# State space stage: normalization, SiLU and residual of two tiles at once on 128 partitions, variance matmul in another PSUM bank, convolution one step earlier

### Which function is being tuned?

```python
def _mamba(u, ...):                      # u: (L, 64), per image chain L = all pixels
    xh, z = split(u @ in_proj_w.T)       # 128 channels each
    xc = silu(conv_b + sum(xp[k:k + L] * conv_w[:, k] for k in range(4)))
    dt, Bm, Cm = split(xc @ x_proj_w.T)  # rank 4, 16 states, 16 states
    delta = softplus(dt @ dt_proj_w.T + dt_proj_b)
    h = h * exp(delta * A) + (delta * xc) * B      # scan over L, 16 states
    y = (h @ C + xc * D) * silu(z)

y = y @ out_proj_w.T
p = y @ proj_w.T + proj_b
mu = jnp.mean(p, axis=-1, keepdims=True)
var = jnp.mean(jnp.square(p - mu), axis=-1, keepdims=True)
p = (p - mu) * jax.lax.rsqrt(var + LN_EPS) * ln_g + ln_b
p = jax.nn.silu(p)
out = p + x
```

### What was edited?

The end of a tile (`post`) is computed for two tiles together. Each tile still has its own gate (`yb`, now two buffers) and its own copy of the residual, which goes into its half of a buffer of 128 partitions. At step 5 behind the second tile of a pair two matmuls project both halves into `pbank`; Square, the variance matmul (with a block-diagonal matrix of 128 x 128), Ln, Exp, the quotient, SiLU and the residual's addition then work on 128 partitions, once for two tiles. The variance goes to `ubank`, between the last copy of B's rests (step 10) and the next rows of x (step 13), which wait for Ln to have read it. Ln and Exp move from step 11 to step 13, the quotient from step 12 to step 15, both behind the second tile. The two convolution matmuls of a tile and the gate's matmul move from step 0 to step 15 of the tile ahead. The loop is unrolled over four tiles instead of two. Left out below: constants in their doubled shapes, first values of buffers, and loops that change only their indices.

```diff
@@ -919,14 +919,14 @@
         wdl = sb("wdl", [P, P])
         wg = sb("wg", [64, 64])
         wf = sb("wf", [P, 64])
-        pbc = sb("pbc", [64, 1])
+        pbc = sb("pbc", [P, 1])
         aexp = sb("aexp", [P, S])
         a = sb("a", [P, S])
         zw = [sb(f"zw{i}", [P, 3, C]) for i in range(2)]
         upw = [sb(f"upw{i}", [P, 4 * P]) for i in range(2)]
 
         u2 = [sb(f"u2{i}", [P, TB + 4]) for i in range(2)]
-        ures = [sb(f"ures{i}", [64, TB]) for i in range(2)]
+        ures = [sb(f"ures{i}", [P, TB]) for i in range(2)]
         xc = [sb(f"xc{i}", [P, TB]) for i in range(2)]
         sz = [sb(f"sz{i}", [P, TB]) for i in range(2)]
         dl = [sb(f"dl{i}", [P, TB]) for i in range(2)]
@@ -943,14 +943,12 @@
         lv = e1
         cv = ed
         l2 = e1
-        yb = sb("yb", [P, TB])
+        yb = [sb(f"yb{i}", [P, TB]) for i in range(2)]
         sl = sb("sl", [P, TB])
-        sq = sl[0:64, :]
-        lnr = sl[64:128, :]
-        rs = sb("rs", [64, TB])
-        qn = sb("qn", [64, TB])
-        so = sb("so", [64, TB])
-        ot = [sb(f"ot{i}", [64, TB]) for i in range(2)]
+        rs = sb("rs", [P, TB])
+        qn = sb("qn", [P, TB])
+        so = qn
+        ot = [sb(f"ot{i}", [P, TB]) for i in range(2)]
         h = sb("h", [P, S, TB])
         da = sb("da", [P, 8, TB])
         cc = [sb(f"cc{i}", [P, S + NB, TB]) for i in range(2)]
...
             with sp.Fori(0, B) as b:
-                with sp.Fori(0, PAIRS) as i:
-                    for s in range(2):
-                        g = b * TPI + i * 2 + s
-                        spread(g + 2, s, b * PAIRS + i + 2, False)
+                with sp.Fori(0, PAIRS // 2) as i:
+                    for u in range(4):
+                        s, pp = u % 2, u // 2
+                        g, pair = b * TPI + i * 4 + u, b * PAIRS + i * 2 + pp
+                        spread(g + 2, s, pair + 2, False)
 
                         sp.wait_ge(u_mm, g + 3)
-                        load(g + 4, i * 2 + s + 4, s)
-
-                        sp.wait_ge(add_done, g + 2)
-                        sp.dma_start(out[b, :, bass.ds((i * 2 + s) * TB, TB)], ot[s][:, :])\
-                          .then_inc(out_dma[s], 16)
-            for s in range(2):
-                sp.wait_ge(out_dma[s], 16 * (TILES // 2 + s))
+                        load(g + 4, i * 4 + u + 4, s)
+
+                        if s == 1:
+                            sp.wait_ge(add_done, pair + 2)
+                            for half in range(2):
+                                sp.dma_start(out[b, :, bass.ds((i * 4 + pp * 2 + half) * TB, TB)],
...
@@ -1098,17 +1099,17 @@
                     pool.wait_ge(xc_done, tau + 1)
                     pool.tensor_tensor(du[par][:, :], dl[par][:, :], xc[par][:, :], ALU.mult).then_inc(du_done, 1)
 
-            def post(n, g, s, k):
-                if n == 4:
-                    residual(g, 1 - s, k)
-
-            def residual(g, par, k):
-
-                pool.wait_ge(so_done, g + 1)
-                pool.wait_ge(ures_done, g)
-
-                pool.wait_ge(out_dma[par], k * 16)
-                pool.tensor_tensor(ot[par][:, :], so[:, :], ures[par][:, :], ALU.add).then_inc(add_done, 1)
+            def post(n, s, pair, pp, k):
+                if n == 4 and s == 0:
+                    residual(pair, 1 - pp, k)
+
+            def residual(pair, q, k):
+
+                pool.wait_ge(so_done, pair + 1)
+                pool.wait_ge(ures_done, pair * 2)
+
+                pool.wait_ge(out_dma[q], k * 32)
+                pool.tensor_tensor(ot[q][:, :], so[:, :], ures[q][:, :], ALU.add).then_inc(add_done, 1)
 
             def inputs(k, g, par, count, first):
 
...
@@ -1176,17 +1179,19 @@
                         dve.wait_ge(du_done, tau - 1)
                     dve.tensor_tensor(dl[par][:, :], l2[:, :], vbank[:, :], ALU.add).then_inc(dl_done, 1)
 
-            def post(n, g, s):
+            def post(n, g, s, pair):
                 if n == 3:
                     dve.wait_ge(sum_mm, (g + 1) * S)
-                    dve.wait_ge(pc_mm, g)
+                    dve.wait_ge(pc_mm, pair)
                     dve.wait_ge(sz_done, g + 1)
-                    dve.tensor_tensor(yb[:, :], ybank[:, :], sz[s][:, :], ALU.mult).then_inc(yb_done, 1)
-                if n == 12:
-                    dve.wait_ge(rs_done, g + 1)
-                    dve.wait_ge(so_done, g + 1)
-                    dve.scalar_tensor_tensor(qn[:, :], pbank[0:64, :], pbc[:, :], rs[:, :], ALU.add,
-                                             ALU.mult).then_inc(qn_done, 1)
+                    dve.tensor_tensor(yb[s][:, :], ybank[:, :], sz[s][:, :], ALU.mult).then_inc(yb_done, 1)
+
+            def quotient(pair):
+
+                dve.wait_ge(rs_done, pair + 1)
+                dve.wait_ge(add_done, pair)
+                dve.scalar_tensor_tensor(qn[:, :], pbank[:, :], pbc[:, :], rs[:, :], ALU.add,
+                                         ALU.mult).then_inc(qn_done, 1)
 
             def inputs(n, g, par):
 
...
@@ -1226,25 +1231,29 @@
                 step(n, 0, 0, True)
                 prep(n, 1, 1, True)
             with dve.Fori(0, B) as b:
-                with dve.Fori(0, PAIRS) as i:
-                    for s in range(2):
-                        g = b * TPI + i * 2 + s
+                with dve.Fori(0, PAIRS // 2) as i:
+                    for u in range(4):
+                        s, pp = u % 2, u // 2
+                        g, pair = b * TPI + i * 4 + u, b * PAIRS + i * 2 + pp
                         for n in range(K, S):
 
                             step(n, g, s, True)
+                            if n == S - 1 and s == 0:
+                                quotient(pair)
                         for n in range(K):
                             step(n, g + 1, 1 - s, False)
-                            post(n, g, s)
+                            post(n, g, s, pair)
                             prep(n, g + 2, s, False)
+            quotient(TILES // 2)
 
         @block.scalar
         def _(act):
...
@@ -1271,8 +1280,8 @@
                         if not first:
                             act.wait_ge(yb_done, tau - 2)
                         act.activation(sz[1 - par][:, :], ubank[:, :], ACT.Silu).then_inc(sz_done, 1)
-                    if not first:
-                        finish(tau - 2)
+                    if pair is not None:
+                        finish(pair)
                     act.preload_act_table_set(LN_EXP)
                 if n == 4:
                     act.wait_ge(v_mm, tau + 1)
@@ -1304,29 +1313,32 @@
                     act.wait_ge(last_mm, tau + 1)
                     act.copy(bcs[par][0:32, :], ubank[0:32, :]).then_inc(bcs_done, 1)
 
-            def finish(g):
-
-                act.wait_ge(qn_done, g)
-                act.wait_ge(add_done, g)
+            def finish(pair):
+
+                act.wait_ge(qn_done, pair + 1)
                 act.activation(so[:, :], qn[:, :], ACT.Silu, bias=w("lnb"), scale=w("lng")).then_inc(so_done, 1)
 
-            def post(n, g, s):
+            def roots(pair):
+
+                act.wait_ge(var_mm, pair + 1)
+                act.activation(sl[:, :], ubank[:, :], ACT.Ln, bias=w("eps")).then_inc(lnr_done, 1)
+                act.wait_ge(lnr_done, pair + 1)
+                act.wait_ge(qn_done, pair)
+                act.activation(rs[:, :], sl[:, :], ACT.Exp, scale=-0.5).then_inc(rs_done, 1)
+
+            def post(n, g, s, pair, pp):
+                if n == -3 and s == 0:
+                    roots(pair)
                 if n == -2:
 
+                    lo, shift = 64 * s, 2 + s
                     act.wait_ge(u2_done, g * 2 + 2)
-                    act.wait_ge(add_done, g)
-                    act.copy(ures[s][:, :], u2[s][0:64, 2:2 + TB]).then_inc(ures_done, 1)
-                if n == 8:
-                    act.wait_ge(pc_mm, g + 1)
-                    act.wait_ge(var_mm, g)
-                    act.activation(sq, pbank[0:64, :], ACT.Square, bias=pbc[:, :]).then_inc(sq_done, 1)
-                if n == 11:
-                    act.wait_ge(var_mm, g + 1)
-                    act.activation(lnr, pbank[64:128, :], ACT.Ln, bias=w("eps")[64:128, :])\
-                       .then_inc(lnr_done, 1)
-                    act.wait_ge(lnr_done, g + 1)
-                    act.wait_ge(qn_done, g)
-                    act.activation(rs[:, :], lnr, ACT.Exp, scale=-0.5).then_inc(rs_done, 1)
+                    act.wait_ge(add_done, pair)
+                    act.copy(ures[pp][lo:lo + 64, :], u2[s][lo:lo + 64, shift:shift + TB]).then_inc(ures_done, 1)
+                if n == 8 and s == 1:
+                    act.wait_ge(pc_mm, pair + 1)
+                    act.wait_ge(var_mm, pair + 1)
+                    act.activation(sl[:, :], pbank[:, :], ACT.Square, bias=pbc[:, :]).then_inc(sq_done, 1)
 
             def decay(n, g, par, first):
                 c = g * S + n
...
@@ -1361,31 +1373,35 @@
```

(137 more changed lines are left out.)

### What does the profiler show before the change?

How to read it: one execution, slowest core, us unless ns; L and a number is a source line. 1 busy time by engine, 2 the same in 40 slices (tenths; PEclk the granted TensorE clock), 3 DMA queues, 4 the chain that set the end, 5 groups by cost and what they waited for, 6 DMA issues and landing times.

```text
span 11293.7 us, 162217 instructions
## 1 busy us (share of the span) xinstructions
PE 10443.9 (92%) x35555; PEld 3854.4 (34%) x35816; DVE 9586.9 (85%) x12534; ACT 7753.8 (69%) x12782; POOL 8018.2 (71%) x6496
## 2 busy tenths in 40 slices
PE   5999999999999899999999999999999999999998
PEld 2333333333333333333333333333333333333333
DVE  6555555555555799999999999999999999999999
ACT  2434444344343688888888888888888888888888
POOL 6143141340400699999999999999999999999999
PEclk9999999999999999999999999999999999999999
DMA  2011011010100344444444444444444444444444
GB/s 64 11 26 33 3 33 33 3 33 11 26 3 3 137 186 176 177 186 172 181 185 171 184 181 173 185 178 176 186 174 179 186 171 182 182 171 185 179 174 186
DMA packets 408766, 1435.32 MB, mean 127 GB/s; under 512 B 180387, under 2 KB 180515, under 8 KB 268199
## 3 DMA queue, kind: packets, MB, share of 16 engines
q1 hardware_dynamic: 408486, 1431.85, 34.0%
HBM read 1380.04 MB, written 51.62 MB: 127 GB/s over the span
## 4 chain that ended last, share of the span: by engine, by line
DVE 25%; issue 24%; PE 8%; ACT 5%; POOL 3%; DVEq 2%; POOLq 0%; ACTq 0%; DMA 0%; SPq 0%
DVE bbank L1198 12%; DVE h L1219 10%; POOL e L1095 3%; PE vbank L1402 2%; PE vbank L1401 2%; PE ybank L1453 2%; DVE qn L1188 2%; ACT L1276 1%; ACT sz L1273 1%; PE ubank L1405 1%; PE bbank L1443 1%; ACT da L1343 1%; ACT so L1311 1%; DVE dl L1177 1%; DVE yb L1184 1%
## 5 line engine op out<-in xcount | busy, mean ns | idle before, releaser
L1129 POOL TENSOR_TENSOR pr<-h,cc 128x512 f32<-128x512 f32 x4109 | 5154.4, 1270 | 543.0 <-DVE h L1219 542.2
L1219 DVE TENSOR_TENSOR_SCAN h<-da,h,bbank 128x512 f32<-128x512 f32 x3596 | 4502.1, 1263 | 0.0
L1453 PE MATMUL ybank<-pr,m_small 128*128 128x512 f32 x8212 | 4141.7, 595 | 0.6 <-POOL pr L1129 0.6
L1343 ACT ACTIVATE da<-dl,a 128x512 f32<-128x512 f32 x3599 | 2445.5, 713 | 148.6 <-DVE dl L1177 138.6
L368 DVE TENSOR_REDUCE mpart<-s 128x1 f32<-128x512 f32 x2048 | 1344.7, 685 | 1364.3 <-PE s L688 1357.7
L1198 DVE TENSOR_TENSOR bbank<-bbank,du 128x512 f32<-128x512 f32 x3597 | 2421.2, 673 | 4.4 <-POOL du L1099 2.4
L638 ACT ACTIVATE prob<-st 128x512 f32<-128x512 f32 x2048 | 1102.4, 595 | 1889.4 <-PE st L820 1855.9
L1443 PE MATMUL bbank<-bcs,selb 96*128 96x512 bf16 x3598 | 1387.4, 386 | 473.9 <-DVE h L1219 467.3
L1453 PEld LDWEIGHTS ybank<-pr,m_small 128*128 128x128 f32 x8212 | 1519.5, 191 | 830.0 <-POOL pr L1129 378.1
L297 POOL TENSOR_TENSOR qm<-qf,qh 128x512 bf16<-128x512 f32 x56 | 64.9, 1159 | 2044.4 <-ACT qh L613 2044.3
L1443 PEld LDWEIGHTS bbank<-bcs,selb 96*128 96x128 bf16 x3598 | 345.4, 96 | 2191.8 <-DVE h L1219 1790.0
(11 more groups left out here) (164 smaller groups left out, 12470.9 us busy)
## 6 DMA issues: line engine op xcount, KB each, us to landing
cc<-c_rows SPq DMA_DIRECT2D x1032, 1024.0 KB, 8.1
cc<-c_rows SPq DMA_DIRECT2D x258, 512.0 KB, 11.5
upw<-up SPq DMA_DIRECT2D x260, 256.0 KB, 10.3
xin<-x SPq DMA_DIRECT2D x128, 512.0 KB, 6.6
out<-ot SPq DMA_DIRECT2D x256, 128.0 KB, 2.3
zw<-zn_tokens SPq DMA_DIRECT2D x780, 32.0 KB, 10.5
c_rows<-crows SPq DMA_DIRECT2D x258, 36.0 KB
zn_tokens<-znb SPq DMA_DIRECT2D x64, 128.0 KB, 2.0
```

Of the source, the lines that this page charges most:

```text
L1129: pool.tensor_tensor(pr[:, n % 8, :], h[:, n, :], cc[par][:, n, :], ALU.mult).then_inc(prod_done, 1)
L1219: dve.tensor_tensor_scan(h[:, n, :], decay, inp, h[:, n, TB - 1:TB], ALU.mult, ALU.add).then_inc(scan_done, 1)
L1343: act.activation(to, dl[par][:, :], ACT.Exp, scale=a[:, n:n + 1]).then_inc(da_done, 1)
L1453: pe.matmul(ybank[:, :], w("ident"), pr[:, n % 8, :], start=False, stop=(n == S - 1))\
```

### What were the times without the change?

| | before |
|---|---|
| median of 3 runs | 11294.72 us (11294.07 to 11296.56) |
| the profiled execution: its own time, span | 11295.56 us, 11293.7 us |
| mean granted TensorE clock | 0.995 of full speed |
| busy, share of the span: PE, DVE, ACT, POOL | 92%, 85%, 69%, 71% |
| the 26 last of 40 slices: DVE, POOL, ACT | 90% or more, 90% or more, 80% or more |

### Did it help?

Change in run time: +0.46%.

| | before | changed |
|---|---|---|
| median, us | 11295.64 (11294.07 to 11300.39, 4 runs) | 11348.76 (11348.58 to 11349.93, 4 runs) |
| ratio | | 1.0046, interval 1.0031 to 1.0061 |
| profiled execution: its own time, span, us | 11295.56, 11293.7 | 11349.93, 11347.9 |

The changed kernel is slower by 53 us, where 133 us less had been forecast. (The medians of this table are of the runs that were timed side by side.)

What follows compares the result with a forecast made beforehand. The prediction took VectorE, busy 992.5 of 1000 us, to bound the state space stage. From 11295 us it took 82 for quotients and 56 for a wait, giving 11157, and said 11162 as some wait may stay; range 11135 to 11225.

Steps and rivals of the forecast that it cites:

- 128 x 0.64 = 82 us: State space stage, VectorE: one of two quotients per pair goes, 0.64 us each on 64 or 128 partitions; 82 us less.
- I expect the 0.44 us wait to go: Step 10's scan on VectorE: its wait per pair for ACT's late decay ends as the convolution moves forward; 56 us less.
- No VectorE work is added: State space stage: the change gives VectorE no additional work; no size of its own in the sum.
- The strongest way to the other side: TensorE's in-order waits for ACT delay B's rows for VectorE, about 1 us per tile: +174 us, 11469 us; slower 0.07.

### Why was the prediction wrong?

**The main cause.** The changed kernel is slower because it moved the quotient from ahead of a meeting point of VectorE and POOL to behind it. Once per tile VectorE's multiplication of step 15 needs `du`, the product of delta and `xc`, from POOL. POOL reaches `du` after ten operations without a gap, 12.3 us from the scan of step 7. VectorE's own list up to that point took as long before the change, or 0.5 us longer, partly because it held a quotient of 0.64 us. Without it VectorE stands 0.7 us for `du`, 169.6 us in 244 waits from 3950 to 11150, and the quotient that is left, one per pair of tiles, comes behind the wait and costs its full 0.64 us. With nothing but this quotient put back ahead of the meeting point the kernel took 11262.2 us beside 11299.0 us of the kernel before; with nothing but POOL's `du` moved ahead by one operation it took 11182.6 us. As it stands, the changed kernel took 11348.8 us beside 11295.6 us.

The two lists close a loop, which bounds what can be won on VectorE. In the kernel before, VectorE went from the multiplication at 7012.93 to the end of the scan of step 7 at 7029.56, 16.6 us, and POOL needed 12.3 us from there to the next `du`. With the two hand-overs that is about 29.1 us per tile, an estimate from these rows, where the kernel before took 29.26 us (1128 instructions of VectorE in 1000 us, 33 per tile): some 0.2 us per tile, or 50 us in 256 tiles, were there to be won. In the changed kernel the quotient that is left lies inside this loop: from one wait for `du` to the next a tile took 29.14 us without it (7008.78 to 7037.92) and 29.79 us with it (7037.92 to 7067.71).

**"128 x 0.64 = 82 us" for half of the quotients.** This is the step that failed. The size of the instruction was right: 0.64 us from its start to the next one, on 64 as on 128 partitions. Its worth was not: both quotients of a pair were taken from a place where they ran beside POOL's ten operations, and came back as waits, and one was put where nothing runs beside it that VectorE waits for. An engine that is busy 99% of the time sets the pace alone only if no other engine's chain takes as long between two of their meeting points. The prediction set POOL's 928 us of 1000 beside VectorE's 992.5 and took VectorE for the bound; it gave POOL's chain no term. From the scan of step 7 to `du` POOL had no idle time at all; its gaps lay in the steps up to 7, where it waits for the scans. The trace of before showed it: in one of two tiles the multiplication started 0.04 us after `du` ended, with no wait listed. The prediction's sum, 138 us less in 256 tiles, needs 28.7 us per tile, which is under the loop's 29.1.

**"I expect the 0.44 us wait to go", 56 us.** This was VectorE's wait, once per pair of tiles, for a decay that ACT wrote late; the convolution was moved one step earlier to end it. It went, and the move alone is worth about that: with only the convolution moved earlier the kernel before took 11253.5 us, 46 us less. There a tile takes the loop's 29.1 us, so this term alone nearly uses up what the loop leaves, and the two terms of the sum could not be added. In the changed kernel the 56 us were given back, since the wait for ACT had stood ahead of the same meeting point. With the convolution back in its old place the changed kernel took 11339.4 us, no difference beyond the intervals.

**"No VectorE work is added."** True, and no guard: the order changed, and the same work behind the meeting point costs more than ahead of it.

**The strongest way to the other side that was named.** The prediction feared that TensorE's new in-order waits for ACT would make the rows of B late for VectorE, by about 1 us per tile. The kernel did become slower, but not in that way. TensorE does stand at step 15 for the copies of the next rows (10.3 us in 16 waits in 480 us, 0.64 us each), and its lead hides nearly all of it. VectorE's waits in the changed kernel from 3950 to 11150:

```profile
DVE bbank L1203 <- POOL du L1100: 169.6, 244, 0.7
DVE bbank L1203 <- PE bbank L1467: 6.6, 25, 0.3
```

Nor is TensorE's clock the cause: its mean grant was 0.995 before and 0.992 in the changed kernel, and 0.988 in the fastest of the kernels, the one with `du` moved ahead.

The Trainium skill (Perfetto Trace Analysis, Optimization Strategy) advises to look for the gaps on the engine that one optimizes, to find the instruction whose semaphore ends them, and to let that dependency start sooner. The trace of the changed kernel agrees: its only regular gap on VectorE, 0.7 us per tile, led to POOL's `du`, and starting that sooner took 170 us away. Before the change this gap was next to nothing and could not be found in this way.

### What carries over to other kernels?

When work is taken from the busiest engine, look for the next point where it needs another engine's result, and ask when that result is there: time that is saved ahead of such a point is worth only the slack at it, and that is read from the two timelines, not from busy shares. A list that names no wait does not show slack; compare the end of the producer with the start of the consumer. And when an instruction may stand in several places, put it where the engine would wait anyway, ahead of the meeting point, or let the other engine make the needed result sooner.

### What did the runs show of the hardware?

In the changed kernel with POOL's `du` moved ahead by one operation (11182.6 us), VectorE had rare waits of 1.1 us for TensorE's rows of B, and the granted clock fell ahead of the two that were followed here. Busy time of that kernel around one of them (length, PE, PEld, DVE, ACT, POOL, then the mean granted clock, the DMA share and GB/s), with a finer stretch as the last line, and the timelines of VectorE and TensorE there:

```profile
7444.00:7448.00 4.00, 3.53 (x10) 1.13 (x9) 4.00 (x6) 0.57 (x1) 4.00 (x5) 1.00 1.02 414
7448.00:7452.00 4.00, 2.51 (x5) 0.45 (x4) 4.00 (x5) 3.29 (x6) 4.00 (x4) 0.85 1.01 426
7452.00:7456.00 4.00, 4.00 (x19) 2.15 (x19) 4.00 (x6) 2.62 (x6) 4.00 (x4) 0.73 1.00 385
7456.00:7460.00 4.00, 4.00 (x11) 1.46 (x10) 2.93 (x4) 3.48 (x6) 4.00 (x5) 1.00 0.03 11
...
7451.00:7454.00 3.00, 3.00 (x14) 1.18 (x12) 3.00 (x4) 1.91 (x5) 3.00 (x4) 0.50 0.98 412
```

```profile
...
7459.63 0.70 DVE L1203 TENSOR_TENSOR bbank<-bbank,du 128x512 f32<-128x512 f32 x1 [1.07 <-PE bbank L1467]
...
```

```profile
...
7446.46 1.02 PE L1477 MATMUL ybank<-pr,m_small 128*128 128x512 f32 x2
...
7450.37 0.39 PE L1467 MATMUL bbank<-bcs,selb 96*128 96x512 bf16 x1 [1.49 <-DVE h L1224]
7450.59 1.75 PE L1477 MATMUL ybank<-pr,m_small 128*128 128x512 f32 x2
...
```

TensorE stood idle for 1.49 us, until 7450.37, for a scan of VectorE. From 7451 to 7454 the grant was 0.50, the lower of its two levels (1.2 of 2.4 GHz), while TensorE worked off what had piled up: the pair of matmuls into `ybank` that ran into this stretch took 1.75 us, and one at the full grant ahead of it 1.02 us. VectorE's wait of 1.07 us followed at 7458.6. The same order stands around the wait at 7342.8, with an idle time of 1.48 us and a grant of 0.50 behind it. There are 39 such waits and 42.5 us in the stage from 3950 to 11150; that the lower clock is their cause was not tried.
